# A Mamba layer's gate y*silu(z): from VectorE to GpSimd, with a copy of y by ScalarE

**Profiler page.** One profiled execution on the slowest core, in us unless ns is written; L12 is line 12 of the kernel. 1 busy time (PEld: TensorE's weight loads), 2 busy tenths in 40 slices (PEclk: granted clock), 3 DMA queues, 4 the chain that ended last, 5 costly groups with the idle time before them and its releaser, 6 DMA issues. The chain is left out here.

```text
span 667.8 us, 8682 instructions
## 1 busy us (share of the span) xinstructions
PE 477.3 (71%) x1985; PEld 235.2 (35%) x1985; DVE 558.2 (84%) x950; ACT 386.8 (58%) x666; POOL 505.8 (76%) x289
## 2 busy tenths in 40 slices
PE   0895767985895796798589476658978414987873
PEld 0342221341331232133133113214533314977863
DVE  2459999999999999999999999999669692655553
ACT  1488964983893787498289277634361102655552
POOL 5603899899899979989989997997344634777774
PEclk9997987997798799799779779877879655999998
DMA  7084624613703432461371365247003698877760
GB/s 186 4 156 100 126 49 97 128 28 90 140 14 86 108 77 47 99 126 25 87 139 22 83 179 137 48 95 252 1 0 127 225 186 316 293 278 283 287 205 16
DMA packets 47309, 82.54 MB, mean 124 GB/s; under 512 B 9453, under 2 KB 18993, under 8 KB 47024
## 3 DMA queue, kind: packets, MB, share of 16 engines
q1 hardware_dynamic: 42752, 76.51, 43.3%
q0 software_dynamic: 2496, 4.76, 2.8%
q10 hardware_dynamic: 2032, 0.95, 0.6%
HBM read 31.46 MB, written 9.45 MB: 61 GB/s over the span
## 5 line engine op out<-in xcount | busy, mean ns | idle before, releaser
L415 POOL TENSOR_TENSOR h<-h,bc_rep 128x2048 f32<-128x2048 f32 x63 | 285.3, 4528 | 12.1 <-POOL carry L407 12.1
L505 DVE TENSOR_TENSOR_SCAN h<-da,carry,dbu 128x512 f32<-128x512 f32 x228 | 278.9, 1264 | 12.2 <-PE y_ps L852 7.9
L852 PE MATMUL y_ps<-h,gather 128*32 128x512 f32 x496 | 142.7, 729 | 42.1 <-POOL h L415 42.1
L682 ACT ACTIVATE da<-delta_rep,a_rep 128x512 f32<-128x512 f32 x228 | 149.6, 713 | 5.3 <-DVE h L505 4.4
L490 DVE TENSOR_TENSOR dbu<-w_ps,bc_rep 128x512 f32<-128x512 f32 x228 | 145.3, 683 | 1.2 <-PE w_ps L834 1.2
L834 PE MATMUL w_ps<-w,spread 128*128 128x512 f32 (+1 forms) x114 | 68.5, 685 | 43.5 <-DVE h L505 24.2
L852 PEld LDWEIGHTS y_ps<-h,gather 128*32 128x32 f32 x496 | 31.0, 130 | 154.6 <-issue 95.6
L407 POOL COPY carry<-h 128x4 f32 (+1 forms) x63 | 11.9, 189 | 72.9 <-DVE h L505 72.9
L795 PE MATMUL pa<-xn_t,w_tap 128*128 (+1 forms) x128 | 58.6, 610 | 2.2 <-ACT ln_relu L634 1.3
L1223 POOL DMA_INDIRECT rows<-x_rows,id_in x39 | 38.1, 976 | 22.8 <-DMA x_rows<-x_ext 11.2
L1234 POOL DMA_INDIRECT out<-done_rows,id_out x39 | 39.7, 1017 | 17.4 <-issue 9.1
(11 more groups left out here) (198 smaller groups left out, 705.2 us busy)
## 6 DMA issues: line engine op xcount, KB each, us to landing
now<-record SPq DMA_DIRECT2D x39, 579.0 KB, 4.0
bc_rep<-bc_scratch SPq DMA_DIRECT2D x32, 512.0 KB, 10.4
delta_rep<-delta SPq DMA_DIRECT2D x256, 64.0 KB, 2.0
record<-w_turned SPq DMA_DIRECT2D x2, 2048.0 KB, 11.3
x_rows<-x_ext SPq DMA_DIRECT2D x4, 532.0 KB, 9.5
x_ext<-in_L_attn_x SPq DMA_DIRECT2D x4, 512.0 KB, 10.5
xn_t<-in_L_ffn_W SPq DMA_DIRECT2D x1, 2048.0 KB, 9.4
w_turned<-xn_t SPq DMA_DIRECT2D x1, 2048.0 KB, 14.0
```

Source lines behind the costliest of these rows:

```text
L415: g.tensor_tensor(hk, hk, c_rep, ALU.mult).then_inc(hc_done, J)
L505: v.tensor_tensor_scan(h[:, k % H_RING, :], da_bank[k][:, :] if on_pool(f, k) else da[:, k % DA_RING, :], dbu_pool[:, k, :] if on_pool(f, ...
L682: a.activation(da_bank[k][:, :] if on_pool(f, k) else da[:, k % DA_RING, :], delta_rep[:, gr, :], ACT.Exp, scale=a_rep[:, gr, j:j + 1]).th ...
L852: last = t.matmul(y_ps[half][DG * q:DG * q + DG, :], gather[:, :], h[:, k % H_RING, :], start=False, stop=(j == J - 1))
```

**Timings so far.**

| what | us |
|---|---|
| median of 3 runs | 670.6 |
| the profiled execution's own time | 669.56 |
| its span | 667.8 |
| VectorE busy | 558.2 (84%) |
| GpSimd busy | 505.8 (76%) |
| TensorE busy | 477.3 (71%) |
| ScalarE busy | 386.8 (58%) |
| VectorE, scans, 228 of the plain form | 278.9 |
| VectorE, `mul`, 228 | 145.3 |
| GpSimd, products with C, 63 | 285.3 |

**Task.**

```python
# Mamba layer on 2 x 2048 tokens, 128 features, inner width Din = 256, N = 16 states
u = silu(conv(u) + b);  delta = softplus(dt @ dt_proj_w + dt_proj_b)
def step(h, xs):                       # selective scan along the tokens
    dA_t, dBu_t, C_t = xs              # exp(delta*A), delta*B*u
    h = dA_t * h + dBu_t
    y = einsum('bdn,bn->bd', h, C_t)
    return (h, y)
y = y + u * D
y = y * silu(z)                        # the gate
out = residual + y @ out_proj_w
# a routed feed-forward layer follows; the change does not touch it
```

**Patch.** GpSimd gets the gate of both halves: half 1 of the chunk before ahead of its group 2, half 0 ahead of its group 7. ScalarE copies y out of PSUM into `yg` first (ahead of that: after its tiles 14 and 26), and TensorE may start the next sum in the bank once the copy is done. VectorE keeps only the gate of half 1 of the last chunk.

```diff
+            def gate(f, half):                       # on GpSimd
+                pool.wait_ge(y_out_done, 2 * f + half + 1)
+                pool.wait_ge(zg_done, 2 * f + half + 1)
+                g.tensor_tensor(yg[:, half, :], yg[:, half, :], zg[:, at(f % UZ, 1), half, :].rearrange("p o t -> p (o t)"),
+                                ALU.mult).then_inc(yg_done, 1)
             def body(f, third, first, second, finish):
                 for gr in range(G):
+                    if finish and gr == 2:
+                        gate(f - 1, 1)
+                    if gr == 7:
+                        gate(f, 0)
...
-            def gate(f, half):                       # on VectorE
-                dve.wait_ge(nsum_done, 4 * f + 2 * half + 2)
-                if half == 0 and (not isinstance(f, int) or f >= 1):
-                    dve.wait_ge(op_done, f)
-                dve.wait_ge(zg_done, 2 * f + half + 1)
-                v.tensor_tensor(yg[:, half, :], y_ps[half][:, :],
-                                zg[:, at(f % UZ, 1), half, :].rearrange("p o t -> p (o t)"),
-                                ALU.mult).then_inc(yg_done, 1)
+            def last_gate():                         # the same for half 1 of chunk CHUNKS - 1 alone
...
                 for k in range(0, K, 2):             # VectorE's loop
-                    if finish and k == 10:
-                        gate(f - 1, 1)
-                    if k == 26:
-                        gate(f, 0)
...
+            def y_out(f, half):                      # on ScalarE
+                act.wait_ge(nsum_done, 4 * f + 2 * half + 2)
+                if half == 0 and (not isinstance(f, int) or f >= 1):
+                    act.wait_ge(op_done, f)
+                a.activation(yg[:, half, :], y_ps[half][:, :], ACT.Identity).then_inc(y_out_done, 1)
...
+                    if finish and k == 14:           # ScalarE's loop, after exp_tile(f, k)
+                        y_out(f - 1, 1)
+                    if k == 26:
+                        y_out(f, 0)
...
                     if not isinstance(f, int) or f >= 1:   # TensorE, ahead of a half's first sum
-                        pe.wait_ge(yg_done, 2 * f - 1 + half)
+                        pe.wait_ge(y_out_done, 2 * f - 1 + half)
```

More of the change, by code:

```diff
@@ L182, in mamba_layer @@
         yg_done = sem("yg_done")
+        y_out_done = sem("y_out_done")
         op_done = sem("op_done")
@@ L471, in delta_u @@
                 v.tensor_tensor(w[:, 0, :, :], delta[:, :, :], u[:, 0, :, :], ALU.mult).then_inc(w_ready, 1)
-            def gate(f, half):
-                dve.wait_ge(nsum_done, 4 * f + 2 * half + 2)
-                if half == 0 and (not isinstance(f, int) or f >= 1):
-                    dve.wait_ge(op_done, f)
-                dve.wait_ge(zg_done, 2 * f + half + 1)
-                v.tensor_tensor(yg[:, half, :], y_ps[half][:, :],
-                                zg[:, at(f % UZ, 1), half, :].rearrange("p o t -> p (o t)"),
-                                ALU.mult).then_inc(yg_done, 1)
+            def last_gate():
+                f = CHUNKS - 1
+                dve.wait_ge(nsum_done, 4 * f + 4)
+                dve.wait_ge(op_done, f)
+                dve.wait_ge(zg_done, 2 * f + 2)
+                v.tensor_tensor(yg[:, 1, :], y_ps[1][:, :], zg[:, f % UZ, 1, :], ALU.mult).then_inc(yg_done, 1)
             def mul(f, k):
@@ L553, in _ @@
                 v.bn_stats(stats[:, i, :], x_all[:, i, :])
-            gate(CHUNKS - 1, 1)
+            last_gate()
             for i in range(SCORED // 4, SCORED):
```

**After the run.** New time over old: 1.0159, so slower.

The changed kernel takes 681.09 us (median of 4 runs, 680.75 to 682.68) against 671.0 us before (4 runs, 670.16 to 671.92): a ratio of 1.0159, 95% interval 1.0131 to 1.0187, so about 9 to 13 us slower. The profiled execution took 682.68 us, its span is 680.8 us (before: 667.8).

The account below looks back on a forecast made before the run. VectorE and GpSimd together were taken to bound the loop, joined by a ring as tight as VectorE. Seven boundaries cost 3.5 us, the last chunk returns about 1.1: +2.4 us, forecast 673.0 us, range 668.5 to 677.0.

Parts of the forecast that it names:

- The direction: Whole kernel: slower, given a chance of 0.50, against 0.17 for faster and 0.33 for within 0.3%.
- the mechanism in the loop: Chunk loop: GpSimd's gate of half 0 ahead of group 7 delays group 7, its sum and the scan of tile 8.
- the loop's term: Seven chunk boundaries: 0.5 us lost at each, 3.5 us in all.
- the last chunk's term: Last chunk: no further ring follows, so about 1.1 us comes back.
- VectorE saves two gates a chunk: VectorE in each chunk: two gates removed, each holding it 0.58 us, in all 1.16 us.
- The loop is a ring: Chunk boundary: GpSimd's group 7, TensorE's sum, scan of tile 8, tiles 8 to 11, GpSimd's third group; as tight as VectorE.
- The gate of half 0 ahead of group 7 lengthens it: Inside the ring: group 7, its sum and the scan of tile 8 come 1.29 us later.
- the gate of half 1 in the pause ahead of group 2 costs nothing: GpSimd's 2.68 us wait at the next chunk's third group: the product, estimated at 1.29 us, fits there at no cost.
- The ring loses 0.5 us at each of seven boundaries: Chunk boundaries: ring grows by about 0.7 us, less some 0.2 us of slack; 3.5 us in all.
- 0.2 us of slack: Scan of tile 8: starts at 288.39 after the sum ends at 288.08, read as 0.3 us to spare; some 0.2 us deducted.
- ScalarE's copies fit in its idle time: ScalarE: the added copies of y fit in its idle time, so no term was added for them.
- the last chunk gives 1.1 us back: Last chunk: no further ring follows it, so about 1.1 us is deducted from the loop's 3.5 us.

**Why the prediction was right and wrong.**

The prediction was 673.0 us with a range from 668.5 to 677.0; measured were 681.09 us. The direction (slower, given a chance of 0.50) and the mechanism in the loop were right; the loop's term was too small, and the last chunk's term had the wrong sign because a wait was left out of it.

- *VectorE saves two gates a chunk, 0.58 us each.* VectorE makes 15 gates fewer and is busy 6.7 us less in all. It bought nothing where VectorE then waits.
- *The loop is a ring: GpSimd's group 7, TensorE's sum, VectorE's scan of tile 8, GpSimd's group 2. The gate of half 0 ahead of group 7 lengthens it; the gate of half 1 in the pause ahead of group 2 costs nothing.* This is the larger part of the outcome, and shown: with the two gates of the last chunk given back to VectorE, the kernel still took 676.68 us (1.0103 times the time before), and with only the gate of half 0 moved in addition from ahead of group 7 into the pause it took 670.06 us (1.0003 times). The same work in another place is 6.6 us cheaper, so the gate's place in the ring, not GpSimd's load, costs it. One product took 1.27 us; 1.29 was estimated.
- *The ring loses 0.5 us at each of seven boundaries between chunks, 3.5 us: the product's 1.29 us, less the 0.58 us of a gate that VectorE no longer makes, less 0.2 us of slack.* Too small. The slack was read off one boundary, from the 0.3 us between the end of the sum (288.08) and the scan that needs it (288.39). One chunk earlier, where that scan does wait 0.74 us for the sum, the same 0.31 us lies between them: the sum below ends at 232.57 and the scan starts at 232.88. So this is the hand-over and not slack.

```profile
226.22 6.35 PE L852 MATMUL y_ps<-h,gather 128*32 128x512 f32 x16 [1.14 <-POOL h L415]
```

At five of the seven boundaries before, the scan starts 0.23 to 0.31 us behind the sum; only two leave some 0.35 us more. Without the slack the prediction's own terms make 0.7 us a boundary, 4.8 us in all. By the traces the stretch with the loop is 4.0 to 5.7 us longer in the five kernels that have the gate ahead of group 7. From group 1 of the first chunk to group 5 of the last it is 6.1 to 7.4 us longer in these five, and 0.06 us longer in the kernel with both gates in the pause. By the timed runs, with the last chunk's gates as before, it is 1.03% or 6.9 us (interval 5.0 to 8.7). The sum in the ring took between 5.04 and 6.35 us from boundary to boundary before the change (granted clock 0.71 and 0.57), and the ring with it.

- *ScalarE's copies fit in its idle time, and the last chunk gives 1.1 us back.* This step failed: the prediction put the wait of a copy at nothing. ScalarE is busy 58% of the span, but it works in order. In the last chunk its copy of half 0, put after tile 26, waits 5.35 us for a sum, and base (the scaled input to which the layer's result is added), the exponentials and the evictions of the transposed weights wait behind it; TensorE's next transposes wait for those evictions (3.35 us) and its last sums stand behind the transposes. The stretch from GpSimd's group 6 to the end of the layer grew from 16.79 to 22.54 us. With only that gate back on VectorE the kernel took 676.44 us (1.0089 times), and with the copy left on ScalarE but put after its last eviction 674.64 us beside 668.6 before (1.0091 times), where the whole change is at 1.0159. So the copy's place costs about 0.7% or 4.6 us, where 1.1 us were to come back; the one gate saved gave 0.58 us. The Trainium skill, "Perfetto Trace Analysis", section "Tensor Engine Instruction (MATMUL, LD_WEIGHTS)", says that ScalarE, VectorE and GpSimd take their instructions in strict order; the trace agrees: before, base started 0.74 us after the start of GpSimd's group 5 (492.11 and 491.37), now 6.69 us after it (504.66 and 497.97), behind the copy, though its inputs had nothing to do with the copy.
- *The other copy*, of half 1 after tile 14 of the last chunk, makes GpSimd wait 6.87 us and yet costs nothing that can be measured: giving that gate alone back to VectorE left 682.74 us (1.0180 times the time before), and with the other gate back already it made no difference either (676.68 us with both back, 676.44 with half 0 alone).

Main cause, outright: GpSimd's gate ahead of group 7, inside a ring that had next to no slack, about 6.6 us; and ScalarE's copy after tile 26 of the last chunk, in a queue that TensorE waits for, about 4.6 us. Each is a difference of two medians and uncertain by some 2 us; within that, the two make up the 10.1 us that the kernel lost.

The same page of the Trainium skill, section "Optimizing Scalar/DVE Operations", warns that moving work between VectorE and GpSimd might not help because they share an SBUF read port. No run here shows that as the reason of the loss: a scan took 1264 ns before and 1261 after, GpSimd's product of a group 4528 ns in both. Only at the end of the last chunk, where both engines multiply `h` by C at the same time, do both take longer after the change: GpSimd's two products of 128x512 take 2.94 us and VectorE's two 2.51, with 2.0 us of overlap; before, with 0.5 us of overlap, they took 2.49 and 1.63. The last sum started only after both had ended.

**What to carry to other kernels.**

When work moves from the busiest engine to one with a pause, ask at which point of the other engine's queue it lands, not whether its share of busy time leaves room: the same 1.27 us product cost nothing that could be measured in the pause, and lengthened the loop where it stood ahead of the group that the next sum needs. And a gap between two rows is slack only if it is wider than the gap that stays where the second row does wait for the first. Before an instruction that waits is put into an in-order queue, list what stands behind it and who waits for that, and do so for the first and last rounds of a loop too, where the queue holds other work. A long wait in the profile (6.87 us here) is no loss by itself; follow the engine that sets the end.

**What the runs showed of the hardware that was not expected.**

The same stretch of the last chunk, from the scan of tile 8 to GpSimd's group 5, took either 36.2 us or 38.8 us in the changed kernels, whatever was changed in it. The windows of two of them, with both gates of the last chunk on VectorE (first) and with only half 1 there (second); columns are the stretch, its length, busy time with instruction counts of TensorE, its weight loads, VectorE, ScalarE and GpSimd, granted TensorE clock (1 is full speed), DMA share and GB/s:

```profile
460.37:480.44 20.07, 16.75 (x67) 9.04 (x67) 15.07 (x18) 7.95 (x16) 12.58 (x5) 0.74 0.39 142
480.44:496.59 16.15, 11.53 (x64) 9.15 (x63) 13.28 (x14) 9.31 (x18) 4.71 (x3) 0.79 0.01 1
```

```profile
460.42:481.80 21.38, 18.07 (x67) 9.46 (x67) 15.07 (x18) 7.94 (x16) 13.71 (x5) 0.68 0.42 150
481.80:499.26 17.46, 12.84 (x64) 10.30 (x63) 13.28 (x14) 9.30 (x18) 4.71 (x3) 0.70 0.00 1
```

The instruction counts of all engines are the same. TensorE's granted clock differs, 0.74 and 0.79 of full speed against 0.68 and 0.70, and its busy time grows by 2.6 us, as much as the stretch (38.84 - 36.22), in which ScalarE and TensorE answer each other. GpSimd's busy time differs in the first window too (12.58 and 13.71 us), but the kernel before has 13.34 there and the short form. In the short form the clock stands at 1.00 (2.4 GHz) in the 2 us from 476.37, in which the sum of groups 0 and 1 starts, and that sum takes 3.63 us; in the long form it stands at 0.50 (1.2 GHz) in the 2 us from 476.42, and the sum takes 4.24 us. The kernel with both gates of the loop in the pause was profiled in the long form (38.84 us, clock 0.68 and 0.70), the kernel before in the short (35.88 us, 0.74 and 0.78). That is 2.96 us and takes back the 2.9 us that its loop had gained, and both spans are 667.8 us. Whether the other runs of that kernel took the long form too is not shown; the granted clock over their whole span was 0.850 to 0.862, and 0.857 to 0.872 for the kernel before beside them. It is also the +2.97 us in this stretch of the changed kernel, which therefore isn't the copy's: with the copy still after tile 14 but half 0 copied last, the stretch took 36.21 us. What chooses the form was not tried, and neither was the +1.23 us in the feed-forward layer, which varied between 145.85 and 149.30 us in the kernels tried.
